# Tile loads on ScalarE, weights in half pieces, another prologue order, a regrouped tail

### What is the reference?

```python
def attention(x, context, Wq, Wk, Wv, Wo, bo):        # x 32x128x256, context 32x128x192, 16 heads of 64
    q, k, v = x @ Wq, context @ Wk, context @ Wv
    attn = softmax(einsum('bqhd,bkhd->bhqk', q, k) / 8)
    return einsum('bhqk,bkhd->bqhd', attn, v).reshape(32, 128, 1024) @ Wo + bo

def ffn(x, Wg, bg, W1, b1, W2, b2, gamma, beta):      # 8 experts, hidden 1024, two experts for each token
    vals, idx = top_k(x @ Wg + bg, 2)
    combine = softmax(vals) placed at idx             # zero for the other experts
    y = gelu(x @ W1[e] + b1[e]) @ W2[e] + b2[e]       # for each expert e
    return layer_norm(x + sum_e combine[e] * y) * gamma + beta

x = x + attention(layer_norm(x), context, ...)
x = x + ffn(layer_norm(x), ...)
```

### What was edited?

SyncE loads the first two tiles at the end of attention, ScalarE the others, after it has copied the tile's weight and token number into `meta`, one column pair for each slot. Weights come in halves of 512 KB, each issued when the one before has landed. The last group's z gets a buffer of its own; the second copy of z's rows is made one step after the first. The steps of the splits and the order of SyncE's stores move. The prologue's order is x statistics, x rows, keys and values, queries. In the tail VectorE takes statistics of four groups at a time and does all products with gamma.

```diff
-SPLIT_STEPS = {0: [0], 1: [1], 2: [2], 4: [3], 5: [4], 6: [5, 6], 7: [7]}
+SPLIT_STEPS = {0: [0], 1: [1], 2: [2], 5: [3], 6: [4, 5], 7: [6, 7]}
...
     def load(self, eng, e):
-        eng.dma_start(self.w1_hi[:, at].bitcast(F32), self.w_split[4 * e + 0]).then_inc(self.came, 16)
-        eng.dma_start(self.w1_lo[:, at].bitcast(F32), self.w_split[4 * e + 1]).then_inc(self.came, 16)
-        eng.dma_start(self.w2_hi[:, at].bitcast(F32), self.w_split[4 * e + 2]).then_inc(self.came, 16)
-        eng.dma_start(self.w2_lo[:, at].bitcast(F32), self.w_split[4 * e + 3]).then_inc(self.came, 16)
+        done += 32
+        for n, to in enumerate((self.w1_hi, self.w1_lo, self.w2_hi, self.w2_lo)):
+            for half in range(2):
+                eng.wait_ge(self.came, done)
+                cols = slice(half * (WIDE // 2), half * (WIDE // 2) + WIDE // 2)
+                at = slice(r * WIDE + cols.start, r * WIDE + cols.stop)
+                eng.dma_start(to[:, at].bitcast(F32), self.w_split[4 * e + n, :, cols]).then_inc(self.came, 16)
+                done += 16
...
# SyncE, a group of attention
                 if last:
                     drained(sp, g, ("q5", 0), ("k5", 0), ("v5", 0))
                     ...
                     weights.load(sp, 0)
-                store_piece(g, 5)
-                store_piece(g, 6)
-                store_piece(g, 7)
+                for n in range(4, PIECES):
+                    store_piece(g, n)
...
-            load_c(0)
             load_x(0)
+            load_c(0)
...
+            sp.wait_ge(tables_ready, 1)
+            sp.wait_ge(scattered, 16 * 2 * GB * NG)
+            for s in range(2):
+                row = sp.value_load(tables.x_row[0:1, bass.ds(s, 1)], min_val=0, max_val=E * REGION)
+                sp.dma_start(tile[:, s, :], routed_in[bass.ds(row, P), :]).then_inc(tile_in[s], 16)
...
# GpSimd, attention
-                for k in range(2):
-                    for b in range(GB):
-                        last = pool.tensor_scalar(z[:, b, k, 0:D], x2[:, b, :], ...)
+                for b in range(GB):
+                    last = pool.tensor_scalar(z[:, b, 0, 0:D], x2[:, b, :], ...)
                 last.then_inc(z_ready, 1)
+            def second_rows(g):                   # called at RESIDUAL_STEP
+                for b in range(GB):
+                    pool.tensor_scalar(z_of(g)[:, b, 1, 0:D], x2[:, b, :], ...)
                 number(g)
...
             normalise_in(0)
+            for n, (hi, src) in enumerate(((wq_hi, wq_stage), (wo_hi, wo_stage))):    # stood ahead of normalise_in(0)
+                pool.wait_ge(w_in[2 + n], 16)
+                pool.tensor_scalar(hi[:, :, :].rearrange("p k n -> p (k n)"), src, 1.0, 0.0, ALU.mult, ALU.add).then_inc(late_hi, 1)
...
# VectorE, the last group
-            dve.wait_ge(z_stored, 16 * (NG - 1))
-            dve.wait_ge(scattered, (16 * 2 * GB) * (NG - 1))
             for b in range(GB):
-                last = nc.vector.tensor_scalar(z[:, b, 0, 0:D], x2[:, b, :], ...)
+                last = nc.vector.tensor_scalar(z_last[:, b, 0, 0:D], x2[:, b, :], ...)
...
# GpSimd, experts
             def add_rows(s, j):
+                if not (fixed and s < 1):
+                    pool.wait_ge(added, s * 16)
+                pool.wait_ge(meta_ready, s + 1)
+                pool.tensor_copy(token[:, j:j + 1], meta[:, bass.ds(s, 1), 1]).then_inc(token_ready, 1)
+                pool.wait_ge(token_ready, s + 1)
                 pool.wait_ge(y_ready, s + 2)
                 pool.indirect_dma_start(out=sum_dram, ...).then_inc(added, 16)
-            def keep_meta(s, j):
-                pool.wait_ge(rt_full, s + 1)
-                if not (isinstance(s, int) and s < 2):
-                    pool.wait_ge(added, s * 16 - 16)
-                ...
-            def load(s, j):
-                row = from_table(pool, tables.x_row, s + 2, E * REGION)
-                pool.dma_start(tile[:, j, :], routed_in[bass.ds(row, P), :]).then_inc(tile_in[j], 16)
...
# ScalarE, experts
+            def step(s, j, more=True):
+                gelu(s)
+                high_inputs(after)
+                keep_meta(after, 1 - j)
+                high_hidden(s)
+                if more:
+                    load(after, 1 - j)            # the tile of slot s + 3
...
# VectorE, experts
             def outputs(s, j):
+                if not (isinstance(s, int) and s < 2):
+                    dve.wait_ge(added, s * 16 - 16)
...
# tail: VectorE
-            for i in range(NG // 2):
-                scale(i)
-                if i:
-                    finish(i - 1)
-            finish(NG // 2 - 1)
+            scale(0)                              # statistics of groups 0 to 3
+            scale(1)                              # of groups 4 to 7
+            for g in range(NG):
+                finish(g)                         # times gamma; GpSimd then issues add_out(g)
```

More of the change, by code:

```diff
@@ L49 @@
 PIECES = 2 * WIDE // PIECE
-LOADED = 6 * 16
+LOADED = 10 * 16
 CONSTS = 10
+TAIL = NG // 2 * GB
 TILE_BITS = 7
@@ L160, in build @@
         tables = Tables(keep)
+        tile = keep("tile", [P, 2, ROW], F32)
+        tile_in = [whole.enter_context(nc.semaphore(f"tile{j}_in")) for j in range(2)]
         ring = Ring(nc, whole, keep, w_split, b1, b2)
         attention(nc, x, ctx_in, Wq, Wk, Wv, Wo, bo, Wg, bg, beta, flat, sum_dram, routed_in,
-                  W1, W2, w_split, ident, cells, ring, tables)
-        experts(nc, routed_in, ident, cells, ring, tables, sum_dram, gamma, flat)
+                  W1, W2, w_split, ident, cells, ring, tables, tile, tile_in)
+        experts(nc, routed_in, ident, cells, ring, tables, tile, tile_in, sum_dram, gamma, flat)
 class Ring:
@@ L241, in attention @@
 def attention(nc, x, ctx_in, Wq, Wk, Wv, Wo, bo, Wg, bg, beta, out, sum_dram, routed_in,
-              W1, W2, w_split, ident, cells, weights, tables):
+              W1, W2, w_split, ident, cells, weights, tables, tile, tile_in):
     with ExitStack() as ctx:
@@ L268, in attention @@
         region_at = sb("region_at", [P, E])
-        xin, xn = sb("xin", [P, GB, D]), sb("xn", [P, GB, D])
+        tokens = sb("tokens", [P, GB * 2 * ROW])
+        xin = tokens[:, 0:GB * D].rearrange("p (b d) -> p b d", b=GB)
+        xn = tokens[:, GB * D:2 * GB * D].rearrange("p (b d) -> p b d", b=GB)
+        z_last = tokens[:, :].rearrange("p (b k n) -> p b k n", b=GB, k=2)
         x_bo = sb("x_bo", [P, GB, D])
@@ L421, in turn @@
                     next_x(g + 2 if isinstance(g, int) else sp.snap(g + 2))
+                if not first:
+                    store_x2(ago)
                 store_piece(g, 3)
@@ L491, in _ @@
             pool.wait_ge(const_ready, CONSTS)
[L493 to L496, removed]
             def normalise_in(g):
@@ L520, in normalise_out @@
                     carry(pool, cells[:, 1, :])
-                for k in range(2):
-                    for b in range(GB):
-                        last = pool.tensor_scalar(z[:, b, k, 0:D], x2[:, b, :], rstd[:, GB + b:GB + b + 1], shift[:, GB + b:GB + b + 1], ALU.mult, ALU.add)
+                for b in range(GB):
+                    last = pool.tensor_scalar(z[:, b, 0, 0:D], x2[:, b, :], rstd[:, GB + b:GB + b + 1], shift[:, GB + b:GB + b + 1], ALU.mult, ALU.add)
                 last.then_inc(z_ready, 1)
+            def second_rows(g):
+                for b in range(GB):
+                    pool.tensor_scalar(z_of(g)[:, b, 1, 0:D], x2[:, b, :], rstd[:, GB + b:GB + b + 1], shift[:, GB + b:GB + b + 1], ALU.mult, ALU.add)
                 number(g)
             def number(g):
-                pool.tensor_copy(z[:, :, :, D + 1:D + 2].rearrange("p b k n -> p (b k) n"),
+                pool.tensor_copy(z_of(g)[:, :, :, D + 1:D + 2].rearrange("p b k n -> p (b k) n"),
                                  ids[:, bass.ds(g, 1), :, :].rearrange("p g b k -> p (b k) g")).then_inc(numbered, 1)
@@ L598, in _ @@
             pool.wait_ge(norm_ready, NG + 2)
[L599 to L603, removed]
+            second_rows(NG - 1)
             add_beta(NG - 1)
@@ L611, in halves @@
                 return stage[:, n % 2, 0:INNER], stage[:, n % 2, INNER:2 * INNER]
+            act.dma_start(stage[:, 1, 0:INNER], Wk[0:P, :]).then_inc(w_in[1], 16)
+            act.dma_start(stage[0:DH, 1, INNER:], Wk[P:DC, :]).then_inc(w_in[1], 16)
+            act.dma_start(stage[DH:P, 1, INNER:], Wk[P:DC, :]).then_inc(w_in[1], 16)
             act.dma_start(stage[:, 0, 0:INNER], Wv[0:P, :]).then_inc(w_in[0], 16)
@@ L622, in _, with weights_hi @@
             act.dma_start(wg[:, :, :], Wg.rearrange("(k p) e -> p k e", p=P)).then_inc(small_in, 16)
[L624 to L627 removed]
+            def weights_hi(n, hi, end):
                 act.wait_ge(w_in[n], 48)
@@ L642, in projected, with queries, keys_and_values @@
             def projected(g, m):
+                queries(g, m)
+                keys_and_values(g, m)
+            def queries(g, m):
```

(187 more changed lines are left out.)

56 lines of the change are left out of this document (27 added, 29 removed).

### Where does the old version spend its time?

One profiled execution on the slowest core, in us unless ns is written; L12 is line 12 of the kernel. 1 busy time (PEld: TensorE's weight loads), 2 busy tenths in 40 slices (PEclk: granted clock), 3 DMA queues, 4 the chain that ended last, 5 costly groups with the idle time before them and its releaser, 6 DMA issues. The chain is left out here.

```text
span 1287.1 us, 27314 instructions
## 1 busy us (share of the span) xinstructions
PE 1071.6 (83%) x8003; PEld 935.0 (73%) x8004; DVE 680.3 (53%) x1604; ACT 576.5 (45%) x1346; POOL 689.3 (54%) x1011
## 2 busy tenths in 40 slices
PE   0899998998989899898518979979879979799900
PEld 0688787887878788787417969968769869689800
DVE  5465565765656576556534535535435435355563
ACT  1576565665657566565303323323223323234322
POOL 3445667667776766776533534534535444445423
PEclk9999999999999999999858989989889989899955
DMA  8133343444434243242635252255252343422256
GB/s 261 66 115 116 115 148 111 141 143 130 141 121 162 98 139 139 98 150 78 253 99 185 37 179 37 41 175 156 64 179 37 82 134 83 137 37 41 31 160 108
DMA packets 84632, 152.09 MB, mean 118 GB/s; under 512 B 12240, under 2 KB 53968, under 8 KB 80496
## 3 DMA queue, kind: packets, MB, share of 16 engines
q1 hardware_dynamic: 63632, 115.50, 25.6%
q0 software_dynamic: 17760, 31.08, 12.8%
q10 hardware_dynamic: 3200, 5.00, 1.3%
HBM read 86.33 MB, written 65.22 MB: 118 GB/s over the span
## 5 line engine op out<-in xcount | busy, mean ns | idle before, releaser
L566 POOL TENSOR_TENSOR probs<-probs,row_rec 128x512 f32<-128x512 f32 x128 | 132.9, 1041 | 148.3 <-DVE row_rec L777 148.2
L840 DVE TENSOR_REDUCE neg_max<-s_ps 128x4 f32<-128x512 f32 x128 | 82.5, 686 | 180.0 <-PE s_ps L960 179.8
L1356 PE MATMUL yo_ps<-w_hi,hT_hi 128*128 x568 | 170.6, 300 | 5.4 <-issue 4.2
L1257 ACT ACTIVATE hid<-hid 128x512 f32<-128x512 f32 x142 | 89.7, 632 | 170.3 <-DVE hid L1298 170.3
L655 ACT ACTIVATE probs<-s_ps,neg_max 128x128 f32<-128x128 f32 x512 | 147.3, 386 | 38.8 <-DVE neg_max L840 38.8
L1357 PE MATMUL yo_ps<-w_lo,hT_hi 128*128 x568 | 163.7, 288 | 0.0
L1358 PE MATMUL yo_ps<-w_hi,hT_lo 128*128 x568 | 163.5, 288 | 0.0
L193 POOL TENSOR_TENSOR cells<-cells 128x1 f32<-128x1 f32 x190 | 37.6, 198 | 200.8 <-DMA sum_dram<-y,token 147.3
L1252 ACT ACTIVATE hT_hi<-ht_ps 128x512 fp32r<-128x512 f32 x142 | 77.2, 596 | 147.8 <-PE ht_ps L1396 147.8
L1178 POOL DMA_INDIRECT sum_dram<-y,token x71 | 116.9, 1646 | 28.6 <-DVE y L1303 14.5
L1298 DVE TENSOR_TENSOR hid<-h_ps,b_all 128x512 f32<-128x512 f32 x142 | 98.2, 692 | 57.2 <-PE h_ps L1358 39.0
(11 more groups left out here) (178 smaller groups left out, 2772.3 us busy)
## 6 DMA issues: line engine op xcount, KB each, us to landing
stage<-in_L_ffn_W SPq DMA_DIRECT2D x16, 1024.0 KB, 6.6
w_split<-piece_hi SPq DMA_DIRECT2D x64, 256.0 KB, 2.2
w_split<-piece_lo SPq DMA_DIRECT2D x64, 256.0 KB, 2.4
w_hi<-w_split SPq DMA_DIRECT2D x16, 1024.0 KB, 9.5
w_lo<-w_split SPq DMA_DIRECT2D x16, 1024.0 KB, 11.9
tile<-routed_in POOLq DMA_DIRECT2D x69, 129.0 KB, 2.4
xin<-in_x SPq DMA_DIRECT2D x8, 512.0 KB, 3.6
x_bo<-in_x SPq DMA_DIRECT2D x8, 512.0 KB, 3.8
```

Of the source, the lines that this page charges most:

```text
L566: pool.tensor_tensor(probs[:, m % 2, a, :, :], probs[:, m % 2, a, :, :], row_rec[:, a, :].unsqueeze(2).to_broadcast([P, GB, P]), ALU.mult) ...
L840: nc.vector.tensor_reduce(neg_max[:, a, :], s_ps[:, a, :, :], AX_X, ALU.max, negate=True).then_inc(maxed, 1)
L1257: nc.scalar.activation(hid[:, 512 * a:512 * a + 512], hid[:, 512 * a:512 * a + 512], ACT.Gelu).then_inc(h_ready, 1)
L1356: mm(out, a_hi, b_hi, start=start, stop=False)
```

### How long did it take before?

| what | value |
|---|---|
| median of 3 runs (lowest, highest) | 1288.81 us (1285.56, 1290.82) |
| the profiled execution: its own time, its span | 1290.24 us, 1287.1 us |
| TensorE, VectorE, ScalarE, GpSimd busy | 83%, 53%, 45%, 54% |
| first projection of the queries starts at | 37.5 us |
| end of attention on TensorE, first tile of the experts | about 651 us, 677 us |
| spacing of the expert slots where nothing waits | 6.7 us |
| last result of the experts on TensorE | 1223.8 us |
| last output add issued | 1273.8 us |

### What did the forecast say?

TensorE was taken to set the expert stage's pace, a slot every 6.7 us. Terms: 1289 - 28 (slots) - 16 (attention) - 11 (prologue) + 3 (handover) - 2 (tail) = 1235 us, 8 in 10 between 1212 and 1258.

### Did it help?

Faster: a run takes 6.3% less time than it did.

The kernel after takes 1209.83 us (median of 4 runs, 1208.19 to 1210.64), against 1289.82 us before in the same comparison; the ratio is 0.937, 95% interval 0.932 to 0.942. The profiled execution took 1210.64 us, with a span of 1208.9 us.

What follows compares the result with a forecast made beforehand.

Steps and rivals of the forecast that it cites:

- TensorE's six stalls, 40.4 us: Expert slots: TensorE stands still six times for a tile, its load behind GpSimd's add held up by weights; all should go.
- Net: -28: Expert slots: change in us from the six stalls going, 40.4 us, less some 4 us given back at each of three experts.
- -40 for the waits: Expert slots: the gain if TensorE's six waits for a tile, 40.4 us in all, go.
- +12 given back for late weights: Expert slots: three experts last hardly longer than the serial weight load, so some 4 us is lost at each.
- the 39 of the forecast: Expert weights: eight pieces in series, each near 3.6 us plus about half a microsecond of issue, with biases about 39 us.
- -16 us: Attention: TensorE waits 23.8 us for z in seven waits; half of the rows now come later, saving 16 us.
- The prologue's -11: Prologue: TensorE waits 22.7 us for xn; statistics first and normalising ahead of two weight copies save 11 us.
- The handover's +3: Handover: SyncE's 39 us serial load delays stores and GpSimd's splits, while the last z's 6.1 us wait goes; +3 us in all.
- The tail's -2: Tail: the eight output adds still take 6.5 us each to land and are now bunched; 2 us saved.
- The strongest rival: Expert weights: pieces take 9.5 us each, a load about 81 us, time near 1330 us; chance of slower overall 0.04.

### Why was the prediction wrong?

**The main cause.** Some 56 of the 78 us come from the expert slots, 546.0 to 489.6 us between the first tile and the last output, and the moved tile load is enough for all of them: with ScalarE issuing the tile loads, the rest of the change in place and the weights still loaded whole, four queued at once, the slots took 489.7 us. That kernel's adds were still held up (GpSimd waited up to 8.1 us for one), but nothing that TensorE needs stood behind them any more. With serial pieces (halves of 512 KB, each issued when the one before has landed) put alone into the kernel before, the tile load staying on GpSimd, the slots took 512.2 us.

**The mechanism was right in outline.** The prediction said that TensorE's six stalls, 40.4 us, come from tile loads that wait on GpSimd for an add held up by weights, and that they would go. They went. It credited ScalarE's load and the pieces together; the load alone was enough. It also said that the add sits behind the weights. This is too strong. Of one stall in the kernel before, the timeline of GpSimd gives the landing of the add issued at 740.84 us as
```profile
751.63 0.19 POOL L193 TENSOR_TENSOR cells<-cells 128x1 f32<-128x1 f32 x1 [8.50 <-DMA sum_dram<-y,token]
```
and the windows of the same stretch (window; its length; busy us of TensorE, weight load, VectorE, ScalarE, GpSimd, each with its instructions; granted clock; DMA share; GB/s) are
```profile
743.00:751.60 8.60, 7.11 (x48) 6.12 (x46) 4.43 (x8) 3.87 (x7) 0.13 (x1) 1.00 0.97 319
751.60:756.00 4.40, 0.00 (x0) 0.00 (x0) 0.00 (x0) 0.01 (x1) 2.84 (x7) 0.82 0.99 419
756.00:758.00 2.00, 0.47 (x2) 0.29 (x2) 0.00 (x0) 0.00 (x0) 0.70 (x2) 0.50 0.74 119
758.00:760.00 2.00, 1.75 (x9) 1.53 (x8) 0.42 (x1) 0.38 (x1) 0.43 (x3) 0.50 0.00 0
```
The add landed while the DMA engines stayed 0.99 busy for another 4.4 us, in which 419 GB/s make some 1.8 MB, far more than the 129 KB tile that was loaded there: it shared the engines with the weights rather than following them. The Trainium skill, "DMA: Bandwidth & Descriptors", section "Queues, rings and completion order", says that an engine takes turns between the queues that have work for it; this trace agrees, the add landing 10.8 us after its issue and some 4 us before the traffic fell from 419 to 119 GB/s.

**The step that failed: what a stall costs, "Net: -28".** It was made of -40 for the waits and +12 given back for late weights, and both halves were off. The +12 did not come: the weights were late once, by 1.4 us. That load took about 35 us instead of the 39 of the forecast, from the first bias at 813.5 us to the last piece, issued at 844 and landing some 4 us later. It was a near thing: TensorE wanted those weights at 847.3 us, 33.8 us after the load began, and in the shortest stretch from one load to the next, 41.3 us, there was no such wait. And a stall costs more than its wait, for TensorE worked on at half its clock behind it. The windows above show it: the clock is at 1.00 before the stall, at 0.50 of full speed (1.2 of 2.4 GHz) when the tile comes, and still there when TensorE works again. The timeline of TensorE in the kernel before, after this stall and one slot later:
```profile
757.53 0.69 PE L1367 MATMUL rt_ps<-ident,tile 128*128 128x128 f32 x2 [7.43 <-DMA tile<-routed_in]
758.48 0.57 PE L1356 MATMUL yo_ps<-w_hi,hT_hi 128*128 x1 [0.25 <-issue]
...
762.65 1.04 PE L1396 MATMUL ht_ps<-ident,hid 128*128 128x128 f32 x8
...
766.48 0.37 PE L1356 MATMUL yo_ps<-w_hi,hT_hi 128*128 x1
...
769.39 1.04 PE L1396 MATMUL ht_ps<-ident,hid 128*128 128x128 f32 x8
```
The same output products take 4.2 us after the stall and 2.9 us a slot later; with the slower transposes of the tile a stall costs nearly 2 us more than its wait, by an estimate from this one. Over nearly all slots, for the same work, TensorE was busy 485.9 us before and 471.6 us after:
```profile
692.00:1223.80 531.80, 485.87 (x3209) 438.28 (x3207) 248.43 (x416) 182.38 (x346) 244.10 (x477) 0.96 0.36 89
```
```profile
676.00:1151.60 475.60, 471.60 (x3221) 429.17 (x3220) 248.70 (x417) 187.97 (x415) 188.32 (x345) 1.00 0.43 105
```
The clock stood at 0.50 in six stretches of the first, one at the end of each stall and just behind it:
```profile
754.40:761.20 6.80, 3.41 (x14) 3.02 (x15) 0.42 (x1) 0.38 (x1) 3.33 (x6) 0.50 0.44 130
850.00:860.20 10.20, 5.38 (x24) 4.99 (x25) 0.42 (x1) 0.38 (x1) 4.15 (x8) 0.50 0.46 155
...
sum 47.60, PE 25.91 PEld 23.56 DVE 2.55 ACT 2.30 POOL 19.25; mean PE 4.32 PEld 3.93 DVE 0.42 ACT 0.38 POOL 3.21
```
TensorE worked 25.9 us in them; at full clock that is half the time, so by this estimate the clock makes up to 13 of the 14 us. (It is not all that lengthens busy time: with the pieces put alone into the kernel before, TensorE was busy about 10 us longer than in the kernel after at the same mean clock, and why stays open.) So the terms are 40 us of waits, about 14 us of longer busy time, and 2 or 3 us of small issue waits. That the gate goes by how busy TensorE has lately been is stated in the Trainium skill, "TensorE: Matmul & The Clock Gate", section on the HAM clock gate; the trace agrees, with 1.00 before the stall and 0.50 at its end.

**The same term was missing in attention.** The forecast took -16 us from TensorE's waits for the rows z, and the waits fell by 15.0. Attention fell by 21.4. With both copies of z's rows made together again it took 570.7 us instead of 548.7, the waits were back at 23.8 us, and TensorE was busy 543.9 us at a clock of 0.98 instead of 536.0 at 1.00.

**The prologue's -11 was wrong.** The forecast put x statistics and normalising first and counted only the wait that this removes. The rows were in fact normalised at 13 us instead of 34. But the order moved the wait elsewhere: with x loaded ahead of the context, and Wq and Wo issued over 2 us earlier than before, the context came in at 17.7 us instead of 9.1 (which of the two did it was not tried apart); ScalarE, which copies it, was held by one small load's issue of 9.3 us and began its work at 16.8 us; the split of Wk and Wv then held the keys and values until 30.8 us; and VectorE makes the low half of Wq only after those of Wk and Wv, so the first queries started at 40.9 us instead of 37.5. Two of VectorE's four operations of that split took 2.8 and 3.3 us, beside work of GpSimd, where all four took 1.2 us in the kernel before, with GpSimd idle; that is 3.6 us more, and that GpSimd's work is the reason was not tried. The first scores started at 47.6 us instead of 46.7. With the old prologue put back the kernel took 1213.6 us against 1209.8, no difference beyond the intervals.

**Handover and tail.** The handover's +3 came as +4.6, and its mechanism held: SyncE sat in the first expert's serial load, and GpSimd waited 21.2 us for the store of a piece. But it was the sum of two larger terms. With whole loads the handover took 51.6 us instead of 65.3, so the serial load cost 13.7 us, and the rest of the change had gained 9.1 on the 60.7 of before; those 13.7 us, less smaller differences elsewhere, are why the kernel with whole loads is the faster one, 1201.1 us. The tail's -2 came as -5.9: the last output add was issued 39 us after the last output instead of 50, and half of that was lost behind it, with 18.5 us from there to the end instead of 13.2, while an add, now bunched with others, took 10.3 us to land instead of 6.5.

The strongest rival, a piece as slow as a queued whole load (1330 us), did not happen: a piece took about 3.7 us, the spacing of their issues in one load (817.8 to 844.0 us for seven).

### What carries over to other kernels?

Where a prefetch is issued by an engine that also waits for a store to land, move the prefetch to an engine that does not wait: that was worth more here than thinning out the traffic that held the store up, which cost time elsewhere. Price a stall of TensorE as the wait plus the slower work behind it. A prologue is a chain over several engines, so one shortened wait counts only after the next one on the chain has been looked for.

### What did the runs show of the hardware?

After a wait of 7.4 us TensorE worked on at 0.50 of its clock, and its 24 output products took 4.2 us instead of 2.9; even waits of about 3.4 us, seven in attention, went with 8 us more busy time. One load of 4 KB, the tenth that ScalarE issued, behind the 1 MB each of Wq and Wo, took 9.3 us to issue where it took 0.5 us before, ahead of those two, and all of ScalarE's work stood behind it; why the queue was held was not tried.
